# Five expert tiles moved among the last steps of the attention pipeline, columns turned once per expert, last steps written out

### Which function is being tuned?

```python
x = x + xattn(ctx_1024, layernorm(x))           # q from ctx, keys and values from x and ctx, rope on the keys of x
f = layernorm(x)                                 # 2048 tokens, D = 256
aff = f @ centroids.T
eid = argmax(aff, axis=-1)                       # one expert of E = 8 per token
alpha = sigmoid(sum(f * centroids[eid], axis=-1))
xln = norm(f) * ln_g[eid] + ln_b[eid]
h = relu(xln @ w1[e] + b1[e])                    # for the tokens of expert e, F = 1024
out = x + f + alpha * (h @ w2[e] + b2[e])
```

### What was edited?

From the counts of the first twelve batches, five full tiles (128 tokens of one expert) are chosen: in each 16-tile row of each expert's count, full tiles get a key, and the first five by key are taken. Their expert numbers and table rows are computed on VectorE in steps 15 and 16, their ids and records are gathered, and their products are interleaved with the last pipeline steps, whose order is now written out call by call on each engine. The remaining 18 tiles are counted from all 16 batches, less those already taken. Ids of the last four batches have places of their own (late_place, late_tok) and are scattered by scatter_late.

The columns of ln_g, ln_b and b1 are turned once for all eight experts at the start, and GpSimd copies the 12 columns of a tile's expert into a ring of four. ScalarE now does x_affine, from VectorE. y_base works in place in the record buffer, and the gather into a record buffer waits for y2_out, the end of that buffer's last tile, in place of y2_base.

```diff
+    EARLY, NA = 12, 5
+    NB_T, NCOL = TILES - NA, 2 * KD + FB
-    T_FROM, T_TO = 6, TILES - 1
+    T_FROM, T_TO = NA + 1, TILES - 1
-            for s in range(LOOP_TO, B + SC + 1):
+            for s in range(LOOP_TO, B):
                 step(Step(s, B))
+        t15, t16, t17, t18 = (Step(s, B) for s in range(B - 1, B + 3))
+        b15, b16, b17, b18 = (Step(s, B).behind() for s in range(B, B + 4))
...
# GpSimd
             def gather(t):
-                pool.indirect_dma_start(g_rec[t % 4], None, rec_dram,
+                if t in (0, NA):
+                    pool.wait_ge(idt_ready, 1 if t == 0 else 2)
+                    pool.wait_ge(rec_stored, 16 * (EARLY if t == 0 else B))
+                if t >= 4:
+                    pool.wait_ge(y2_out, t - 3)
+                rows = EARLY * P if t < NA else TOK
+                pool.indirect_dma_start(g_rec[t % 4], None, rec_dram[0:rows, :],
...
+            def load_columns(t):
...
+                if t >= 4:
+                    pool.wait_ge(y2_out, t - 3)
+                e = pool.value_load(tile_e[0:1, t:t + 1], min_val=0, max_val=E - 1)
+                pool.tensor_copy(tcol[:, t % 4, :], columns[:, bass.ds(e, 1), :].rearrange("p a c -> p (a c)"))\
+                    .then_inc(col_in, 1)
...
-            for t in range(4):
-                gather(t)
-            for t in range(TILES + 1):
+            gather_ids(0, NA, EARLY_ROWS)
+            w_low(t15, 0)
+            w_scale(t15, 1)
+            gather(0)
+            gather(1)
+            load_columns(0)
+            gather(2)
+            norm_scales(t17)
...
+            f2(t18)
+            scatter_late(0)
+            scatter_late(1)
+            scatter_late(2)
+            scatter_late(3)
+            gather(4)
+            load_columns(3)
+            scatter(0)
+            load_columns(4)
+            gather_ids(1, NB_T, TABLE_N)
+            gather(5)
...
+            scatter(3)
+            for t in range(NA - 1, TILES):
+                scatter(t)
                 if t + 4 < TILES:
-                    pool.wait_ge(y2_base, t + 1)
                     gather(t + 4)
-                if t >= 1:
-                    scatter(t - 1)
+                    load_columns(t + 4)
...
# VectorE, a step of the tile loop
-                if t + 1 < TILES:
-                    x_affine(r * 4 + (t + 1), r * 4 + (t + 2))
-                if t >= 2:
-                    y_out(r * 4 + (t - 1), t % 2, (t - 2) % 4, r * 16 + 16 * ((t - 4) // 4 + 1), t < 4,
-                          r * 32 + 16 * ((t - 2) // 2 + 1))
+                y_out(t - 2, it)
+                h_bias(t, 0, it)
+                h_bias(t, 1, it)
+                h_low(t, 0, it)
...
# TensorE, behind the loop of the pipeline
-            pe.wait_ge(route_seq, RO_N * B)
-            pe.matmul(ps_o[:, 0:E], tri[:, 1, :], ohcum[0][:, :], start=True, stop=True).then_inc(counts_ps, 1)
...
-            for c, src in enumerate(srcs):
...
-                ins = pe.matmul(ps_s[:, 0, c * NT:(c + 1) * NT], src, oh_e[:, 0:NT], start=True, stop=True)
-            ins.then_inc(cols_ps, 1)
-            pe.wait_ge(cols_ready, 1)
-            pe.wait_ge(idt_ready, 1)
...
-            keep_warm(5, aT[0][:, :, :].rearrange("p n t -> p (n t)"), ps_o)
...
+            turn_ids(NA, 1, ps_u[2])
+            turn_probs(t16, 2)
+            values(t16, 0)
+            project_attn(b16)
+            values(t16, 1)
+            turn_probs(t16, 3)
+            x_turn(0)
+            values(t16, 2)
+            values(t16, 3)
+            x_turn(1)
+            ranks(b16)
+            hidden(0, 0)
+            turn_attn(t17)
+            hidden(0, 1)
+            project_attn(b17)
+            turn_f2(t17, True)
+            hidden(1, 0)
+            affinities(t17, True)
+            hidden(1, 1)
+            project_out(0, 0)
+            turn_f2(t18, True)
+            x_turn(2)
+            ranks(b17)
+            affinities(t18, True)
+            project_out(0, 1)
+            x_turn(3)
+            ranks(b18)
+            hidden(2, 0)
+            hidden(2, 1)
+            project_out(1, 0)
+            project_out(1, 1)
+            hidden(3, 0)
+            x_turn(4)
+            hidden(3, 1)
+            turn_experts()
+            project_out(2, 0)
+            project_out(2, 1)
+            turn_ids(NB_T, 2, ps_u[1])
+            hidden(4, 0)
+            hidden(4, 1)
+            project_out(3, 0)
+            x_turn(5)
```

More of the change, by code:

```diff
@@ L171, in xattn_moe_kernel @@
         tokid = sb("tokid", [P, 2], I32)
+        late_place = sb("late_place", [P, B - EARLY], I32)
+        late_tok = sb("late_tok", [P, B - EARLY], I32)
+        late_step = sb("late_step", [P, 1], I32)
+        keys = sb("keys", [P, E, 16], F32)
+        neg_row = sb("neg_row", [P, E, 16], F32)
+        chosen = sb("chosen", [P, 3 * 8 + NA], F32)
+        top_keys, taken, spread = (chosen[:, 8 * i:8 * i + 8] for i in range(3))
+        early_e = chosen[:, 24:24 + NA]
         tokstep = sb("tokstep", [P, 1], I32)
@@ L181, in xattn_moe_kernel @@
         W1 = KD * FF
-        w1c = [[kT_all[:, 0:2, :].rearrange("p a n -> p (a n)"), kT_all[:, 2:4, :].rearrange("p a n -> p (a n)")],
-               [aw[0][:, 0:W1], aw[1][:, 0:W1]]]
+        w1c = [[aw[0][:, 0:W1], aw[1][:, 0:W1]],
+               [kT_all[:, 0:2, :].rearrange("p a n -> p (a n)"), kT_all[:, 2:4, :].rearrange("p a n -> p (a n)")]]
         g_rec = [over(aw[i // 2], W1 + (i % 2) * 2 * REC, 2 * REC) for i in range(4)]
-        yout = [over(aw[i], W1 + 4 * REC, 2 * D) for i in range(2)]
-        xg = attn[:, 0:D]
-        ybase = rec
+        assert W1 + 4 * REC <= o_wo
+        yout = [xc[0][:, i, :] for i in range(2)]
+        xg = xc[1][:, 0, :]
         hid32 = [k_cos[:, :, :],
@@ new lines, in _ @@
+            load_x1(t16)
+            copy_w1(0)
+            store_record(t16)
+            copy_w1(1)
+            load_x1(t17)
+            load_row(0)
+            copy_w1(2)
+            store_record(t17)
+            load_row(1)
+            copy_w1(3)
+            copy_w1(4)
+            store_record(t18)
+            load_row(2)
+            copy_w1(5)
+            load_row(3)
+            load_row(4)
+            with sp.Fori(0, (T_TO - T_FROM) // 2) as it:
+                for t in (T_FROM, T_FROM + 1):
+                    copy_w1(t, it)
+                    load_row(t - 1, it)
@@ L624, in _, with x_affine @@
             pipeline(act, step)
[L628 to L631, removed]
+            def x_affine(t, it=None):
+                r = 0 if it is None else it
+                act.wait_ge(col_in, r * 4 + (t + 1))
+                act.wait_ge(xgT_ps, r * 4 + (t + 1))
+                if it is not None or t >= 1:
+                    act.wait_ge(xgT_split, r * 4 + t)
+                for k in range(KD):
+                    ins = act.activation(xg[:, k * P:(k + 1) * P], ps_u[2][:, k * P:(k + 1) * P], ACT.Identity,
+                                         bias=tcol[:, t % 4, KD + k:KD + k + 1], scale=tcol[:, t % 4, k:k + 1])
+                ins.then_inc(xg_ready, 1)
@@ L638, in tile_step @@
             def tile_step(t, it=None):
[L639 to L640 removed]
                 if t + 1 < TILES:
[L642 to L647 removed]
+                    x_affine(t + 1, it)
+                h_high(t, 0, it)
+                if t + 1 < TILES:
+                    x_high(t + 1, it)
@@ new lines, in tile_step @@
+                h_high(t, 1, it)
+            exp_pair(t16, 0)
+            w_group(t15, 1)
+            exp_pair(t16, 1)
+            probs_high(t16, 0)
+            f_copy(t16)
+            exp_pair(t16, 2)
+            alpha_tanh(t16)
+            probs_high(t16, 1)
+            attn_high(t16)
+            probs_high(t16, 2)
+            exp_pair(t16, 3)
+            probs_high(t16, 3)
+            x_affine(0)
+            x_high(0)
+            attn_high(t17)
+            x_affine(1)
+            x_high(1)
@@ new lines, in _ @@
+            f_copy(t17)
+            h_high(0, 0)
+            h_high(0, 1)
+            alpha_tanh(t17)
+            h_high(1, 0)
+            f_copy(t18)
+            x_affine(2)
+            x_high(2)
+            h_high(1, 1)
+            x_affine(3)
+            h_high(2, 0)
+            x_high(3)
+            h_high(2, 1)
+            alpha_tanh(t18)
+            h_high(3, 0)
+            x_affine(4)
+            x_high(4)
+            h_high(3, 1)
+            h_high(4, 0)
+            x_affine(5)
@@ L648, in _ @@
+            x_high(5)
+            h_high(4, 1)
+            x_affine(6)
+            x_high(6)
+            h_high(5, 0)
+            h_high(5, 1)
             with act.Fori(0, (T_TO - T_FROM) // 4) as it:
@@ L650, in _ @@
                     tile_step(t, it)
-            for t in range(T_TO, TILES):
-                tile_step(t)
+            tile_step(T_TO)
         @block.gpsimd
@@ L762, in step @@
                 w_scale(before, 1)
+                if st.first(AT):
+                    late_tokens()
```

(253 more changed lines are left out.)

439 lines of the change are left out of this document (240 added, 199 removed).

### What did one profiled run look like?

The page is one execution under the profiler, slowest core; times in us unless marked ns, Lnnn a source line. Parts: engine busy times, 40 slices in busy tenths (PEclk is TensorE's granted clock), DMA queues, the critical chain, the costliest instruction groups (busy, mean ns, idle before and its releaser), DMA issues.

```text
span 434.8 us, 14626 instructions
## 1 busy us (share of the span) xinstructions
PE 391.8 (90%) x4955; PEld 324.6 (75%) x4956; DVE 344.0 (79%) x851; ACT 261.2 (60%) x639; POOL 268.8 (62%) x326
## 2 busy tenths in 40 slices
PE   5889999999999999999999883258999999999992
PEld 2457878877887788788778663147999999999991
DVE  2668988998899899889988973506888888888881
ACT  3579898898989899898989771002222222222220
POOL 2278789889888988988898785331333333333211
PEclk8899999999999999999999989557999999999998
DMA  7334424453343435334523510037787787776520
GB/s 253 118 113 129 161 99 140 130 173 103 118 159 122 132 109 178 101 113 153 158 78 100 146 42 28 27 130 263 271 282 272 256 287 258 247 273 232 222 101 0
DMA packets 38716, 68.21 MB, mean 157 GB/s; under 512 B 5967, under 2 KB 24581, under 8 KB 38672
## 3 DMA queue, kind: packets, MB, share of 16 engines
q1 hardware_dynamic: 34992, 61.19, 41.2%
q0 software_dynamic: 3488, 6.36, 5.2%
q10 hardware_dynamic: 192, 0.08, 0.1%
HBM read 34.73 MB, written 7.33 MB: 97 GB/s over the span
## 4 chain that ended last, share of the span: by engine, by line
PE 83%; DMA 5%; DVE 4%; issue 2%; ACT 2%; POOL 1%; SPq 1%; POOLq 0%; DVEq 0%; ACTq 0%
PE ps_u L1205 29%; PE ps_u L1442 14%; PE ps_s L1205 8%; PE ps_t L1205 7%; PE ps_t L1251 6%; PE ps_s L1241 6%; PE ps_o L1205 5%; PE ps_u L1322 2%; DMA ids_dram<-tokid,placei 2%; PE ps_u L1314 2%; PE ps_u L1332 1%; DMA xc<-in_x_dram 1%; PE ps_u L1422 1%; PE ps_u L1304 1%; ACT probs L519 1%
## 5 line engine op out<-in xcount | busy, mean ns | idle before, releaser
L636 ACT ACTIVATE vh<-k_cos 128x512 f16<-128x512 f32 x23 | 14.5, 630 | 87.1 <-DVE k_cos L1133 87.1
L519 ACT ACTIVATE probs<-ps_s,small 128x256 f32<-128x256 f32 x128 | 59.6, 475 | 5.3 <-DVE small L867 4.5
L867 DVE TENSOR_REDUCE small<-ps_s 128x2 f32<-128x512 f32 x64 | 43.9, 686 | 14.9 <-PE ps_s L1241 14.2
L1442 PE MATMUL ps_u<-w2h,vh 128*128 x184 | 50.2, 273 | 0.0
L1442 PE MATMUL ps_u<-w2l,vh 128*128 x184 | 50.2, 273 | 0.0
L1442 PE MATMUL ps_u<-w2h,vl 128*128 x184 | 50.2, 273 | 0.0
L511 ACT ACTIVATE pTh<-ps_t 128x512 f16<-128x512 f32 x64 | 38.3, 599 | 11.4 <-PE ps_t L1251 11.4
L821 DVE SCALAR_TENSOR_TENSOR pTl<-ps_t,pTh 128x512 f16<-128x512 f32 x64 | 43.6, 682 | 1.0 <-ACT pTh L511 0.3
L1251 PE MATMUL ps_t<-ident,probs 128*128 128x128 f32 x256 | 40.1, 280 | 0.0
L1205 PE MATMUL ps_u<-lnTb,awh 128*128 128x128 f16 x384 | 34.8, 220 | 1.6 <-DVE lnTb L821 0.8
L788 POOL DMA_INDIRECT awh<-rec_dram,idt x12 | 12.2, 1017 | 37.2 <-DVE rec L1149 33.3
(11 more groups left out here) (189 smaller groups left out, 1473.2 us busy)
## 6 DMA issues: line engine op xcount, KB each, us to landing
stage<-in_L_ffn_w_dram SPq DMA_DIRECT2D x32, 512.0 KB, 3.6
kT<-w1h SPq DMA_DIRECT2D x12, 512.0 KB
kT<-w1l SPq DMA_DIRECT2D x12, 512.0 KB
awh<-w1h SPq DMA_DIRECT2D x11, 512.0 KB
awl<-w1l SPq DMA_DIRECT2D x11, 512.0 KB
rec_dram<-rec SPq DMA_DIRECT2D x16, 258.0 KB, 2.7
awl<-awh SPq DMA_DIRECT2D x32, 128.0 KB, 2.0
stage<-in_L_ffn_b_dram SPq DMA_DIRECT2D x23, 128.0 KB, 3.1
```

Of the source, the lines that this page charges most:

```text
L519: ins = act.activation(probs[j % 2][:, i, :], ps_s[:, i, 0:2 * P], ACT.Exp, bias=nmax[j % 2][:, i:i + 1], accum_out=rsum[st.par(AT)][:, h: ...
L636: act.activation(hid[0][par][:, 4 * hf:4 * hf + 4, :], hid32[hf], ACT.Relu).then_inc(hid_high, 1)
L867: dve.tensor_reduce(nmax[j % 2][:, :], ps_s[:, :, 0:2 * P], AX_X, ALU.max, negate=True).then_inc(nmax_ready, 1)
L1442: ins = pe.matmul(ps_u[par][:, 0:D], hid[a][par][:, f, :], (w2h, w2l)[b][:, e, f * D:(f + 1) * D], start=((f, a, b) == split[0]), stop=((f ...
```

### How long did it take before?

| what | value |
|---|---|
| time, median of 3 runs | 436.45 us (436.23 to 440.23) |
| the profiled execution's own time | 436.77 us |
| its span | 434.8 us |
| mean granted TensorE clock | 0.953 of full speed |
| TensorE busy | 391.8 us (90%) |
| VectorE busy | 344.0 us (79%) |
| ScalarE busy | 261.2 us (60%) |
| GpSimd busy | 268.8 us (62%) |

### What did the forecast say?

Bounds: a serial chain of last token places, ids and records before the first expert tile, then TensorE at 5.52 us a tile. Gaining 25 us gives span about 410; 11 given back makes 421, time 422.5 us, range 411 to 433.

### Did it help?

Run time went up by 7.1%.

The change takes 469.39 us (median of four runs, 467.06 to 475.69) against 436.47 us before: a ratio of 1.0715, 95% interval 1.0623 to 1.0807. It is 32.9 us slower. The forecast was 422.5 us.

A forecast was written before the change was run, and what follows sets the result against it.

The forecast's parts named there:

- tile 5 begun 25 us earlier: Start of the first tile needing all counts: near 299.5 us instead of 324.31, 25 us gained.
- the loop gives part back by the late gather: Tile loop: gather of tile t+4 waits behind tile t's output and scatter, 0.7 us for each of fifteen tiles, 11 us.
- The form of the sum: Tile loop: a step that waits lengthens from 5.52 to 6.9 us, the next does not; mean 6.2 us.
- an undisturbed step stays at 5.52 us: Tile loop: TensorE is the bound, at 5.52 us a tile.
- the chain of the last ids stays as it was: Before tile 5: store 7.66, read back 2.81, gather 3.50 us, not shortened, plus about 5 us of hand-overs.
- the ranks come 3 us later: Last batch: its ranks come some 3 us later, as tile work stands in front on TensorE and VectorE.
- five tiles under the drain are worth more than they cost: Between last attention step and first expert tile: hidden and output products of five tiles, 27.6 us of TensorE, placed under the chain.
- the 7% for a slowdown: Whole kernel: chance 0.07 that the change is slower by over 1%.
- The forecast's own slow case: Ids ready 8 us later, gathers landing in 5 us instead of 3.5, 1.4 us a tile: 441 us; no separate chance given.

The follow-up runs named there:

- first profile: The changed kernel as it is, profiled in the slowest of its four executions, 475.69 us.
- the second: The changed kernel run again unaltered for another profile, beside the follow-up runs: 469.69 us, ratio 1.0746 to the kernel before; profiled span 468.3 us.
- the best run: The change with base copied, first two late id scatters issued earlier and expert number read once per tile, against the kernel before: 428.09 us, ratio 0.9809.

### Why was the prediction wrong?

The main cause of the 32.9 us is the tile loop: the records of a later tile were gathered too late, behind the output and the scatter of the tile whose buffer they take. With only those two DMAs swapped, the gather 1.3 us earlier and nothing else changed, the kernel took 445.3 us instead of 469.7, and 21.7 us of that lie in the part that the swap changes; with the base copied to a buffer of its own, so that the gather waits for no output at all, it took 447.1 us. Either way TensorE's waits for gathers were gone from 350 us on and a step fell from 7.0 to 6.0 us. What was to pay for the loop, tile 5 begun 25 us earlier, did not come: it began 0.9 us earlier. Of the 47 us between forecast and measurement (spans of 421 and 468.3 us), about 24 lie ahead of tile 5 and 23 behind it.

**That the loop gives part back by the late gather: right, and mis-sized.** The forecast took 0.7 us for each of fifteen steps, 11 us; the copy of the base gives back 24.7 us. The form of the sum was right: two steps take one undisturbed step and one chain from the end of an output product to the transpose of the gathered records. Both terms were too small. The chain took 7.8 us, not 6.9, because the gather landed in 4.4 us and not in 3.5 (why is not shown: with the two DMAs swapped, gathers landed in 2.4 to 3.8 us beside the same weight copies); the undisturbed step is 6.0 us, not 5.52. That makes (6.0 + 7.8) / 2 = 6.9 us, and 6.99 was measured. The steps from tile 9 to 22 account for 12.6 us (13 x 0.97). The other 12 us fall between tiles 5 and 9, which the forecast left out: there one transpose waited 5.88 us for its gather (first profile; 6.09 in the second), and behind it a hidden product took 4.35 us instead of 2.69. In the ten microseconds from 335 us TensorE was busy for 3.81 and the granted clock was 0.85 of full speed (2.4 GHz); in the next ten the clock was 0.81. In the kernel before it was 1.00 from 330 to 420 us. So waiting cost more than the wait.

**That an undisturbed step stays at 5.52 us: wrong, and nothing in the forecast asked.** In the changed kernel's code the output product is written in two halves, and each half makes TensorE's sequencer read the tile's expert number again. That breaks the weight loads once per tile by up to 0.6 us. With the number read once for both halves, the step fell from 6.01 to 5.58 us, and 5.5 us of the stretch behind the start of tile 5 were gained. The columns' copies on GpSimd and the affine step on ScalarE, which stay in the loop, cost at most 0.05 us a step.

**That the chain of the last ids stays as it was (7.66, 2.81 and 3.50 us) and the ranks come 3 us later, which gives 25 us: wrong, and it is the largest error.** Tile 5 began 0.9 us earlier instead of 25. Two things ate the rest. First, the last batch's places were known 11.7 us later, not 3 (287.6 against 275.9 us): on TensorE the transposed attention of the last batch stands behind tile 0's products, and those stand behind early gathers that took up to 6.9 us to land (first profile; 6.3 in the second). The forecast took interleaved work as if it filled gaps, and never asked what it waits for itself. That share is read from the traces; no run took it away. Second, the ids of four batches are scattered in a row. The forecast priced one scatter, 7.66 us; four, 128 pieces of four bytes each, had their last completion 19.8 us behind the issue of the last one. Everything else landed with them: weight copies of 512 KB on another queue after 15.3 and 20.3 us instead of 3.5 and 4.4, the gather of tile 4 after 19.5 us, and for ten microseconds TensorE had no work at all. With three of the four scatters left out tile 5 began 12.3 us earlier; with all four kept but two of them issued earlier (both times with the base copied as above), the kernel gained 7.9 us (439.2 against 447.1). The Trainium skill, page "DMA: Bandwidth & Descriptors", section "Queues, rings and completion order", says that a DMA engine's completion write lands only after all earlier writes of that engine, across its queues; the copies' landings agree with that, though no run separates it from plain occupation of the engines.

**That five tiles under the drain are worth more than they cost: right only for another order.** With the base copied, two scatters moved and the expert read once, the same idea took 428.1 us, 1.9% under the kernel before. Even so the gain is 8.6 us and not the 25 of the forecast; tile 5 began at 310.7 us, 13.4 us earlier than before. Of these, 5.0 us came with no change of the instructions ahead of tile 5, and what made them is open. From tile 5 to the end this kernel still took 4.1 us longer than before, 3.4 of them between tiles 5 and 9, where VectorE waits for the landings of two early tiles' outputs (6.18 and 5.37 us): GpSimd issues these only after it has waited for the last ids. That is read from the trace and no run changed it.

**The range of 411 to 433 us and the 7% for a slowdown.** The forecast's own slow case (ids 8 us later, landings of 5 us: 441 us) named both weak places, but as a single unlikely case on top of a full gain. Even it lies 28 us under the measured time: tile 5 began 24 us later than forecast and not 8, and the case has no term for the longer undisturbed step.

| share of the change's 33.5 us of span | us |
|---|---|
| gather waits for the tile's output and stands behind its scatter (24.7 given back by the copy of the base) | +24.7 |
| second read of the expert number (120.2 with two reads, 114.7 with one) | +5.5 |
| other steps behind tile 5, left in the best run (114.7 - 110.6) | +4.1 |
| start of tile 5 (323.2 - 324.1), where 25 us were forecast: 12.3 lost to the burst of scatters, 8.7 to later places (read from the traces), the rest not resolved | -0.9 |

### What carries over to other kernels?

When a buffer's release is moved from "read" to "result out", count the whole loop from there to the next use, with the landing times that the loop itself shows and with every DMA that stands ahead on the same queue, and compare it with the time in which the buffer is needed; 1.3 us over or under decided 21.7 us here. Work put into the gaps of a chain brings its own waits, and on an engine that works in order the chain stands behind them: place it only where its data have surely landed. Scatters of tiny pieces should be issued one by one as their indices are known, far ahead of anything whose landing counts.

### What did the runs show of the hardware?

- An indirect scatter of 128 four-byte ids (512 bytes in all) lands 6.2 to 9.1 us behind its issue in the kernel before, and 5.9 to 10.0 us where it stands alone in the others; the output scatter of 128 rows of 1 KB has a median of 2.8 us in the kernel before. The Trainium skill, page "DMA: Bandwidth & Descriptors", section "Specifications", has transfers under 512 bytes done as read-modify-write; no run here shows whether that is the reason.
- Four such scatters in a row stopped unrelated copies between on-chip buffers too: a 512 KB copy took 20.3 us. In 295 to 305 us the DMA engines were busy for 0.52 of the time and moved 67 GB/s, against 0.71 and 228 GB/s with one scatter.
- A read of one number into a register of TensorE's sequencer in the middle of a product cost about 0.4 us a tile in a loop in which TensorE waited for no gather (6.01 against 5.58 us).
- A wait that a profile puts down to another engine by closeness in time need not be one: the 0.2 us in each tile that seemed to be VectorE's went away when only the register read was taken out.
